# A graph network's tile loop: a third buffer for routed rows, keys copied by ScalarE, and a tile's sums made ahead of the second half's routing products

## The chip, the cores and the metric

The kernel runs on one core of one Trainium2 chip. The core has five engines with queues of their own: TensorE (PE in the rows; its weight loads are PEld), VectorE (DVE), ScalarE (ACT), GpSimd (POOL) and SyncE (SP, which issues DMAs). An engine works through its queue in order and waits on semaphores that others count up. The metric is device time in microseconds (us) of one execution; lower is better.

## The reference

Two layers of message passing over one graph of 6,250 nodes with 48 channels and 206,250 edges (100,000 in both directions, and one loop per node), sorted by destination:

```
x = layernorm(x + L0(x));  x = layernorm(x + L1(x))
L0:  out[col] += x[row] * dinv[row] * dinv[col]                  # dinv = 1/sqrt(degree)
L1:  gate  = silu(edge_attr @ W1.T + b1) @ W2.T + b2 + sum(emb[z[src]] * (emb[z[dst]] @ adaptW.T))
     msg   = gate * h[dst] * cos_cutoff(distance) * mult[dst]
     agg[src] += msg;  tot[src] += mult[dst];  out = layernorm(h + agg / tot) * gamma + beta
```

The first layer sums over edges of one destination, which stand side by side. The second sums by source, and the sources are spread over the whole graph.

## The kernel before

A first part counts degrees, builds a table of node rows and works out where each edge's message has to go. A last part reads the messages back by source and finishes both norms. Between them runs the tile loop, which this change is about: 101 tiles of 2,048 edges (16 columns of 128), and a software pipeline over them. Every engine runs the function `over_tiles` over a list of steps, each with a lag: in its iteration T an engine does a step with lag 4 for tile T-4. The order of the list is the order of the engine's queue. The loop body holds six iterations, so that each engine turns (branches back) once in six.

What happens to a tile, in the order of the lags on TensorE and ScalarE:

- GpSimd issues 16 indirect DMAs (`gather`, L719), each of which fetches 128 node rows; after them it issues the `scatter` of the tile six before (L727), which writes that tile's routed rows to memory. It may gather tile t once the sums of tile t-3 are made and its embeddings kept.
- TensorE makes the tile's sums for the first layer (`total`, L851, 16 products into the PSUM tile named `pwin`). ScalarE copies these sums out (`take_sums`, L899), and the tile's embeddings (`keep_emb`, L906).
- Every second tile VectorE runs `normalize` over the sums (a chain of small operations, L1117 to L1147), after which a window of 128 finished nodes is laid out by ScalarE (`window_high`, `window_middle`, and at the end `window_halves`, L941). I call an iteration with `normalize` a normalising one.
- Four iterations later TensorE does both layers of the edge network (`layer1`, L742; `layer2`, L754) and picks the destination rows out of the window (`pick`, L772). `pick(0)` waits for the one-hot of the destinations (`places`, VectorE, L1058), for the window, and for `taken`, the count of `take_sums`, since the sums lie in the same PSUM bank.
- VectorE makes the message (`logits`, `messages`) and splits it with ScalarE into three bf16 parts. It also makes the one-hots that route messages to places (`route_onehots`, L1095). TensorE then multiplies the two (`routes(0)` and `routes(1)`, L816, 56 products each, in five phases), and ScalarE copies each phase into `routed` (`put_routed`, L889).
- From iteration 51 on a share of the last part's work is done early. SyncE loads rows of finished buckets (`erows`), ScalarE copies their keys (`early_places`, tile `emine`, L982), VectorE makes one-hots of these (`early_onehots`, tile `eoh`, L1184) and TensorE sums them (`early_sum`, L837). In VectorE's queue `eoh` stands ahead of the second half's messages and of `places`.
- `rows_of_tile` (L801) on TensorE needs `step_at` (L1070), which stands in VectorE's queue behind `normalize`.

The order of the queues before, cut to the steps that count here:

```
TensorE: layer1(0) pick(0) layer2(0) pick(1) layer1(1) routes(0) early_sum layer2(1) rows_of_tile routes(1) ranks total
ScalarE: take_sums keep_emb silu(0) put_got(0) put_got(1) silu(1) put_routed(0) .. put_routed(1, phases 0 to 2)
         early_places window_middle put_middle(0) put_high(1) put_routed(1, the rest) window_halves put_middle(1)
```

## Time and profile before

| | us |
|---|---|
| median of three runs | 2958.45 |
| lowest and highest of them | 2950.31, 2959.36 |
| the profiled execution | 2955.32 |
| its span, from first to last instruction | 2953.5 |

| engine | busy us | share of the span |
|---|---|---|
| TensorE | 2258.0 | 76% |
| VectorE | 2431.3 | 82% |
| ScalarE | 1436.9 | 49% |
| GpSimd | 2034.2 | 69% |

In the 40 slices of the page the first four are the preparation, the last three or four the last part, and what lies between is the tile loop, from 241 to 2740 us. No engine is busy throughout in it, so the shares don't say what bounds the loop; the waits do, and they differ between its first and its second half.

### The profile page before, as it was taken

To read this page: it belongs to the slowest core of one execution; us is meant where nothing else is said; L and a number is where in the kernel's file an instruction comes from. 1 tells how busy PE (TensorE), PEld (TensorE's weight loads), DVE (VectorE), ACT (ScalarE), POOL (GpSimd) and SP (SyncE) were. 2 spreads that over 40 slices of the span, in tenths; PEclk is the share of its full clock that TensorE was granted. 3 is DMA by queue.
4 is the path that set the end of the run, shared out by engine and by line. 5 is a ranking of instruction groups with operands and counts; after the bars stand their busy time and mean duration, and the time that the engine had idled before them with its cause. 6 is when DMAs were issued, how large, how long until landed. Compare 5 with 4: busy or idle time off the path is not lost.

```text
span 2953.5 us, 73730 instructions
## 1 busy us (share of the span) xinstructions
PE 2258.0 (76%) x25909; PEld 1950.9 (66%) x25909; DVE 2431.3 (82%) x5426; ACT 1436.9 (49%) x3029; POOL 2034.2 (69%) x1852
## 2 busy tenths in 40 slices
PE   6980477888777787777777888788888888888675
PEld 5770366667566676666666677777777777777675
DVE  9994488778787787878888788888888888888798
ACT  7983244545454454544544444444444454545123
POOL 7505777777777777777777777777777777750255
PEclk9765689888888888988998888888888888889897
DMA  8405334444434444434455555444454544452895
GB/s 314 167 0 151 78 102 120 127 118 127 118 115 124 123 119 125 119 116 122 134 149 148 150 149 150 147 146 149 148 148 146 148 147 148 147 148 100 358 391 210
DMA packets 167528, 439.21 MB, mean 149 GB/s; under 512 B 85302, under 2 KB 85302, under 8 KB 147446
## 3 DMA queue, kind: packets, MB, share of 16 engines
q1 hardware_dynamic: 96266, 233.49, 23.7%
q0 software_dynamic: 67888, 194.98, 22.8%
q10 hardware_dynamic: 3004, 5.90, 0.6%
q8 instruction: 220, 3.60, 0.5%
q14 instruction: 150, 1.23, 0.1%
HBM read 291.23 MB, written 142.99 MB: 147 GB/s over the span
## 4 chain that ended last, share of the span: by engine, by line
POOL 36%; issue 18%; PE 17%; DVE 12%; DMA 6%; ACT 2%; DVEq 0%; POOLq 0%; ACTq 0%; SPq 0%
POOL slot L719 34%; DMA erows<-slots 5%; PE acc L1607 4%; PE route L816 4%; PE pwin L772 3%; DVE oh_r L1095 3%; POOL slots L727 2%; PE gate L754 2%; DVE eoh L1184 1%; PE pwin L837 1%; PE phid L742 1%; DVE val L1215 1%; DVE val L1212 1%; ACT routed L889 1%; DVE val L1219 1%
## 5 line engine op out<-in xcount | busy, mean ns | idle before, releaser
L719 POOL DMA_INDIRECT slot<-table,gidx x1616 | 1733.6, 1073 | 610.9 <-issue 610.0
L816 PEld LDWEIGHTS route<-parts,oh_r 128*128 128x128 bf16 x11312 | 780.1, 101 | 95.4 <-issue 70.0
L816 PE MATMUL route<-parts,oh_r 128*128 128x148 bf16 x11312 | 827.1, 234 | 3.4 <-DVE parts L1235 3.1
L1095 DVE TENSOR_SCALAR oh_r<-iota_r,spot 128x896 bf16<-128x896 f16 x1616 | 651.0, 463 | 78.7 <-PE route L816 67.3
L889 ACT ACTIVATE routed<-route 128x444 bf16<-128x444 f32 (+1 forms) x1010 | 508.7, 514 | 271.0 <-PE route L816 260.7
L772 PEld LDWEIGHTS pwin<-win,oh_t 128*128 128x128 bf16 x4848 | 283.7, 124 | 241.3 <-ACT ssum L899 127.1
L772 PE MATMUL pwin<-win,oh_t 128*128 128x80 bf16 (+1 forms) x4848 | 298.7, 237 | 137.5 <-ACT ssum L899 134.8
L851 PE MATMUL pwin<-slot,oh_d 128*128 128x144 bf16 x1616 | 146.6, 254 | 259.5 <-DMA slot<-table,gidx 228.6
L851 PEld LDWEIGHTS pwin<-slot,oh_d 128*128 128x128 bf16 x1616 | 135.9, 150 | 273.1 <-issue 149.9
L742 PE MATMUL phid<-attr,w 80*96 80x512 f32 x404 | 265.3, 744 | 48.5 <-issue 39.5
L754 PE MATMUL gate<-w,hid 97*128 97x96 f32 x1616 | 268.6, 319 | 2.0 <-ACT hid L877 1.9
L950 ACT ACTIVATE got<-pwin 128x640 f32<-128x640 f32 x202 | 142.3, 704 | 245.8 <-PE pwin L772 242.5
L754 PEld LDWEIGHTS gate<-w,hid 97*128 97x128 f32 x1616 | 242.4, 229 | 5.0 <-ACT hid L877 3.1
L963 ACT ACTIVATE parts<-val 128x384 bf16<-128x384 f32 x202 | 104.6, 518 | 261.6 <-DVE val L1219 261.6
L1201 DVE TENSOR_TENSOR prod<-kept,got 128x256 f32<-128x256 f32 x202 | 84.1, 416 | 172.0 <-ACT parts L956 167.4
L727 POOL DMA_INDIRECT slots<-routed,sidx x101 | 106.0, 1049 | 167.6 <-ACT routed L889 133.0
L327 ACT ACTIVATE by_col<-oh_hi 128x832 bf16<-128x832 bf16 x101 | 179.4, 1797 | 16.5 <-DVE oh_lo L467 12.7
L1607 PE MATMUL acc<-rows,onehot 128*128 128x147 bf16 x1785 | 137.7, 241 | 51.6 <-issue 35.8
L877 ACT ACTIVATE hid<-phid,b1c 96x512 f32<-96x512 f32 x202 | 137.4, 680 | 67.4 <-PE phid L742 64.7
L1607 PEld LDWEIGHTS acc<-rows,onehot 128*128 128x128 bf16 x1785 | 132.4, 144 | 56.9 <-issue 56.9
L1184 DVE TENSOR_TENSOR eoh<-number,emine 128x2048 bf16<-128x2048 bf16 x102 | 104.8, 1078 | 61.5 <-ACT emine L982 61.3
L1048 DVE TENSOR_TENSOR oh_d<-number,w 128x2048 bf16<-128x2048 bf16 x101 | 122.8, 1217 | 26.9 <-PE pwin L851 26.9
(228 smaller groups left out, 3297.1 us busy)
## 6 DMA issues: line engine op xcount, KB each, us to landing
rows<-slots SPq DMA_DIRECT2D x51, 1295.0 KB, 8.7
oh_t<-dst_row SPq DMA_DIRECT2D x101, 512.0 KB
erows<-slots SPq DMA_DIRECT2D x51, 777.0 KB
attr<-in_edge_attr SPq DMA_DIRECT2D x101, 320.0 KB
slots<-zeros SPq DMA_DIRECT2D x53, 518.0 KB
slot<-table,gidx POOLq DMA_INDIRECT x1616
table<-tab SPq DMA_DIRECT2D x3, 676.0 KB, 5.5
weight_t<-weights SPq DMA_DIRECT2D x101, 8.0 KB
```

The lines of the kernel that those rows point to most:

```text
L327: e.activation(by_col[:, s % OR], oh_hi[:, s % OR].rearrange("p b g -> p g b"), ACT.Copy).then_inc(laid, 1)
L719: e.indirect_dma_start(out=slot[:, s % (U // 2), g, :], out_offset=None, in_=table0, in_offset=bass.IndirectOffsetOnAxis(ap=gidx[:, s, g:g ...
L727: e.indirect_dma_start(out=perm, out_offset=bass.IndirectOffsetOnAxis(ap=sidx[:, s:s + 1], axis=0), in_=routed[:, s % 2, :], in_offset=Non ...
L742: e.matmul(phid[:, :], w1[:, :], attr[:, s % 2, 512 * m:512 * (m + 1)], start=True, stop=True).then_inc(hidden, 1)
L754: mm = e.matmul(gate[:, 2 * C * k:2 * C * (k + 1)], hid[:, P * c:P * (c + 1)], w2[:, :], start=True, stop=True)
L772: mm = e.matmul(pwin[:, g // 4, first:first + n], oh_t[:, s % 2, m * HC + g, :], win[:, s, AT[k]:AT[k] + n], start=(k == 0), stop=(k == 2) ...
L816: mm = e.matmul(route[:, (NPH * m + phase) % 2, RC * (j - a):RC * (j - a + 1)], oh_r[:, c, slot_of, :], parts[:, s % 2, c, :], start=(c == ...
L851: mm = e.matmul(sums, oh_d[:, s % 2, :, g], rows[:, g, :], start=(g == 0), stop=(g == G - 1))
L889: e.activation(routed[:, s % 2, RC * (HS * m + a):RC * (HS * m + b)], route[:, (NPH * m + phase) % 2, 0:RC * (b - a)], ACT.Copy).then_inc( ...
L950: e.activation(got[:, m].rearrange("p (b k) c -> p b k c", b=2), by_bank[:, :, :, 0:WX], ACT.Copy)
L1095: oh = e.tensor_scalar(oh_r[:, c], iota_r[:, :, :], spot[:, s % 2, c:c + 1], None, ALU.is_equal)
L1607: mm = e.matmul(acc[:, b % 2, 0:3 * MW], onehot[:, b % OS, :, c], rows[:, b % RS, c, 0:3 * MW], start=(c == 0), stop=(c == COLS - 1))
```

## The change

Five edits, which don't depend on each other:

1. `routed` gets three buffers in place of two (`RB = 3`), and with it three semaphores `scattered`. `put_routed` of a tile waits for the scatter of the tile three before, not two.
2. The copy of the keys into the parts leaves VectorE (`keys`, one copy of 128x16 a tile) for ScalarE, which makes it in `put_got(0)`. `split_ok` counts two a tile, not three.
3. TensorE does `total` right behind `rows_of_tile`, ahead of `routes(1)` and `ranks`.
4. ScalarE does `take_sums` and `keep_emb` in the same iteration as `total`, behind the first three phases of `put_routed(1)` and ahead of `early_places`, and not at the start of the next iteration.
5. `normalize` starts its inverse root with three operations, two of which are waited for, in place of four that are all waited for.

(A wait on a memset before the loop goes too.)

```
-        scattered = [sem(f"scattered{s}") for s in range(2)]
+        scattered = [sem(f"scattered{s}") for s in range(RB)]
...
-            routed = sb("routed", [P, 2, ROW], BF16, ph)
+            routed = sb("routed", [P, RB, ROW], BF16, ph)
...
-                        e.wait_ge(split_ok, 3 * t + m + 2)
+                        e.wait_ge(split_ok, 2 * t + m + 1)
...
                                (early_sum, 6, EARLY_FROM), (layer2(1), 4), (rows_of_tile, 4),
-                               (routes(1), 5), (ranks, 3), (total, 0))
+                               (total, 0), (routes(1), 5), (ranks, 3))
...
-                        if m == 0 and since(i, s, 2):
-                            e.wait_ge(scattered[s % 2], 16 * pair_of(i, s))
+                        if m == 0 and since(i, s, RB):
+                            e.wait_ge(scattered[s % RB], 16 * (U // RB * i + s // RB))
...
+                        if m == 0:
+                            e.activation(parts[:, s % 2, :, RC - 1], key16[:, bass.ds((U * i + s) * G, G)], ACT.Copy)
...
-                    over_tiles(e, NT, U, (take_sums, 1), (keep_emb, 1), (silu(0), 4), (put_got(0), 4), (put_got(1), 4), (silu(1), 4),
+                    over_tiles(e, NT, U, (silu(0), 4), (put_got(0), 4), (put_got(1), 4), (silu(1), 4),
...
-                               (put_routed(1, 0, 3), 5), (early_places, 5, EARLY_FROM), (window_middle, 1), (put_middle(0), 4),
+                               (put_routed(1, 0, 3), 5), (take_sums, 0), (keep_emb, 0),
+                               (early_places, 5, EARLY_FROM), (window_middle, 1), (put_middle(0), 4),
...
-                    done(e.tensor_scalar(ve, mv[:, 1:2], EPS, None, ALU.add))
-                    done(e.tensor_scalar(nh, ve, -0.5, None, ALU.mult))
-                    done(e.tensor_scalar(c.bitcast(I32), ve.bitcast(I32), 1, None, ALU.logical_shift_right))
-                    done(e.tensor_scalar(root.bitcast(I32), c.bitcast(I32), -1.0, float(MAGIC), ALU.mult, ALU.add))
+                    e.tensor_scalar(ve, mv[:, 1:2], EPS, None, ALU.add)
+                    done(e.tensor_scalar(nh, mv[:, 1:2], EPS, -0.5, ALU.add, ALU.mult))
+                    done(e.tensor_scalar(root.bitcast(I32), ve.bitcast(I32), -0.5, float(MAGIC), ALU.mult, ALU.add))
...
-                def keys(i, s):
-                    t = U * i + s
-                    if since(i, s, 2):
-                        wait_apart(e, routing, 2 * NPH * (t - 1), passed)
...
-                    e.tensor_copy(parts[:, s % 2, :, RC - 1], key16[:, bass.ds(t * G, G)]).then_inc(split_ok, 1)
...
-                    over_tiles(e, NT, U, (spots, 5), (keys, 5), (logits(0), 5), (onehots, 0), (messages(0), 5), (normalize, 2), (steps_of_groups, 5),
+                    over_tiles(e, NT, U, (spots, 5), (logits(0), 5), (onehots, 0), (messages(0), 5), (normalize, 2), (steps_of_groups, 5),
```

On TensorE, in an iteration of the second half of the loop, from `rows_of_tile` (tile `rank`) to the first `pick` of the next iteration; `route` is the output of `routes(1)`, `pwin<-slot` is `total` and `pwin<-win` is `pick(0)`. Before:

```order
L801 MATMUL rank<-delta_t,step_at 128x1
...
L816 MATMUL route<-parts,oh_r 128x148 [waits rows_ok_f]
...
L787 MATMUL rank<-oh_b,lowered 128x512 [waits sx,placed,ohb]
...
L844 ISA [waits gathered0]
L848 ISA [waits taken,ohd]
L851 MATMUL pwin<-slot,oh_d 128x144 [waits got_ok]
L851 MATMUL pwin<-slot,oh_d 128x144 x15
L742 MATMUL phid<-attr,w 96x512 [waits hid_sb,attr_in1]
...
L772 MATMUL pwin<-win,oh_t 128x83 [waits got_ok,taken]
```

The same place with the change (lines are those of the changed file):

```order
L802 MATMUL rank<-delta_t,step_at 128x1
...
L845 ISA [waits gathered0]
L849 ISA [waits taken,ohd]
L852 MATMUL pwin<-slot,oh_d 128x144 [waits got_ok]
L852 MATMUL pwin<-slot,oh_d 128x144 x15
...
L817 MATMUL route<-parts,oh_r 128x148 [waits rows_ok_f]
...
L788 MATMUL rank<-oh_b,lowered 128x512 [waits sx,placed,ohb]
...
L743 MATMUL phid<-attr,w 96x512 [waits hid_sb,attr_in1]
...
L773 MATMUL pwin<-win,oh_t 128x83 [waits got_ok,taken]
```

The sums and their wait for the gathers now stand between `rows_of_tile` and `routes(1)`; between the sums and the next `pick(0)`, which still waits for `taken`, lie `routes(1)`, `ranks` and `layer1(0)`.

On ScalarE, around the copies of the second half's routed rows (`routed`), in an iteration without `normalize`; `emine` is `early_places`, `ssum` is `take_sums`, `kept` is `keep_emb`, and `hid` is the first step of the next iteration. Before:

```order
L889 ACTIVATE routed<-route 128x444 [waits routing] x3
L982 ACTIVATE emine<-erows 128x21 [waits erows_in]
L971 ACTIVATE parts<-val 128x8x48 [waits rested_f]
L963 ACTIVATE parts<-val 128x8x48 [waits val_ok]
L889 ACTIVATE routed<-route 128x444 [waits routing]
L889 ACTIVATE routed<-route 128x296 [waits routing]
L971 ACTIVATE parts<-val 128x8x48 [waits rested_f]
L899 ACTIVATE ssum<-pwin 128x144 [waits halved,summed_f]
L906 ACTIVATE kept<-slot 128x512 [waits gate_used]
L877 ACTIVATE hid<-phid,b1c 96x512 [waits gated,hidden]
```

The same place with the change:

```order
L889 ACTIVATE routed<-route 128x444 [waits routing] x3
L899 ACTIVATE ssum<-pwin 128x144 [waits halved,summed_f]
L906 ACTIVATE kept<-slot 128x512 [waits gate_used]
L984 ACTIVATE emine<-erows 128x21 [waits erows_in]
L973 ACTIVATE parts<-val 128x8x48 [waits rested_f]
L965 ACTIVATE parts<-val 128x8x48 [waits val_ok]
L889 ACTIVATE routed<-route 128x444 [waits routing]
L889 ACTIVATE routed<-route 128x296 [waits routing]
L973 ACTIVATE parts<-val 128x8x48 [waits rested_f]
L877 ACTIVATE hid<-phid,b1c 96x512 [waits gated,hidden]
```

The two copies have moved from behind the last step of the iteration to ahead of `emine`.

## Rows read from the trace of the kernel before

**Rows 1.** Stretches (start:end): busy us of engines, granted clock, DMA share, GB/s.

```profile
398.80:1567.80 1169.00, 909.85 (x10505) 775.48 (x10505) 954.66 (x2366) 571.54 (x1284) 909.91 (x851) 0.87 0.42 124
1593.40:2654.90 1061.50, 873.20 (x9850) 757.56 (x9848) 896.28 (x2158) 507.87 (x1187) 781.03 (x731) 0.85 0.50 147
...
310.60:352.90 42.30, 16.47 (x118) 11.25 (x119) 17.00 (x46) 7.88 (x18) 32.59 (x32) 0.58 0.33 82
```

**Rows 2.** The line of `take_sums`, near 1593 and near 2655 us.

```profile
L899 ACT ACTIVATE ssum<-pwin x1: 291/291/291, 1593.4 to 1593.4; 128x144 f32<-128x144 f32 x1
...
L899 ACT ACTIVATE ssum<-pwin x1: 267/267/267, 2654.9 to 2654.9; 128x144 f32<-128x144 f32 x1
```

**Rows 3.** Waits, 1593 to 2655 us: total us, times, longest.

```profile
PE pwin L772 <- ACT ssum L899: 126.1, 41, 4.4
...
POOL slots L727 <- ACT routed L889: 62.0, 20, 21.8
...
DVE eoh L1184 <- ACT emine L982: 55.0, 26, 6.5
...
ACT emine L982 <- DMA erows<-slots: 41.6, 31, 5.3
...
PE rank L801 <- DVE step_at L1070: 26.8, 17, 4.4
...
ACT ssum L899 <- issue: 11.9, 7, 2.6
```

**Rows 4.** Timeline of TensorE: start, us, operation, and the idle time before it.

```profile
2113.09 1.19 PE L851 MATMUL pwin<-slot,oh_d 128*128 128x144 bf16 x16
2114.12 1.04 PE L742 MATMUL phid<-attr,w 80*96 80x512 f32 x2
2119.45 1.82 PE L772 MATMUL pwin<-win,oh_t 128*128 128x83 bf16 x24 [4.28 <-ACT ssum L899]
...
2125.78 3.86 PE L816 MATMUL route<-parts,oh_r 128*128 128x148 bf16 x56
```

**Rows 5.** Timeline of ScalarE, the same iteration and the next.

```profile
2110.56 0.54 ACT L889 ACTIVATE routed<-route 128x444 bf16<-128x444 f32 x1 [0.27 <-PE route L816]
...
2117.85 0.82 ACT L941 ACTIVATE win<-win 64x243 bf16<-64x243 bf16 x2
...
2119.13 0.27 ACT L899 ACTIVATE ssum<-pwin 128x144 f32<-128x144 f32 x1
...
2119.82 0.67 ACT L877 ACTIVATE hid<-phid,b1c 96x512 f32<-96x512 f32 x1
...
2136.33 0.24 ACT L982 ACTIVATE emine<-erows 128x21 bf16<-128x21 bf16 x1 [1.04 <-DMA erows<-slots]
```

**Rows 6.** Timeline of VectorE, the same iterations.

```profile
2104.49 0.15 DVE L1135 TENSOR_SCALAR small<-mv 128x1 f32<-128x1 f32 x1
...
2105.24 0.22 DVE L1140 SCALAR_TENSOR_TENSOR small<-small 128x1 f32<-128x1 f32 x1
...
2113.04 2.06 DVE L1184 TENSOR_TENSOR eoh<-number,emine 128x2048 bf16<-128x2048 bf16 x2
...
2122.93 0.18 DVE L1173 COPY parts<-key 128x16 bf16 x1
2123.00 0.41 DVE L1201 TENSOR_TENSOR prod<-kept,got 128x256 f32<-128x256 f32 x1
...
2136.72 2.10 DVE L1184 TENSOR_TENSOR eoh<-number,emine 128x2048 bf16<-128x2048 bf16 x2 [1.98 <-ACT emine L982]
```

**Rows 7.** Timeline of TensorE at `rows_of_tile`, another normalising iteration.

```profile
2353.43 0.37 PE L801 MATMUL rank<-delta_t,step_at 52*128 x2 [3.33 <-DVE step_at L1070]
2353.76 5.46 PE L816 MATMUL route<-parts,oh_r 128*128 128x148 bf16 x56
```

**Rows 8.** Stretches again: behind the wait for `take_sums`, and in rows 7.

```profile
2119.50:2125.20 5.70, 5.70 (x57) 5.37 (x58) 5.63 (x13) 2.32 (x5) 4.48 (x5) 0.50 0.59 214
...
2354.00:2357.30 3.30, 3.30 (x29) 3.30 (x28) 3.26 (x11) 1.36 (x3) 2.69 (x3) 0.50 0.93 262
```

More of the change, by code:

```diff
@@ L63 @@
 OR = 3
+RB = 3
 DEEP = 2048
@@ L618, in tile_programs @@
              hidden, hid_sb, ranked, placed, routing, rows_ok, picked, got_ok, gated, own, gate_used,
-             val_ok, high, rested, mid, split_ok, stepped, group_rows, ones_ok) = (
+             val_ok, high, rested, mid, split_ok, stepped, group_rows) = (
                 sem(n) for n in ("sx", "ohd", "ohb", "oht", "ohr", "summed_f", "taken", "halved", "chain",
@@ L623, in tile_programs @@
                                      "got_ok", "gated", "own", "gate_used", "val_ok", "high", "rested_f",
-                                     "mid", "split_ok", "stepped", "group_rows", "ones_ok"))
+                                     "mid", "split_ok", "stepped", "group_rows"))
             erows_in, ecopied, emade, esummed, emb_kept = (
@@ L697, in early_rows @@
                     if isinstance(v, int) and v == 0:
-                        for par in range(2):
-                            e.wait_ge(scattered[par], 16 * ((EARLY_FROM - 3 - par) // 2 + 1))
+                        for k in range(RB):
+                            e.wait_ge(scattered[k], 16 * ((EARLY_FROM - 3 - k) // RB + 1))
                     else:
@@ L727, in scatter @@
                     e.indirect_dma_start(out=perm, out_offset=bass.IndirectOffsetOnAxis(
-                        ap=sidx[:, s:s + 1], axis=0), in_=routed[:, s % 2, :], in_offset=None
-                        ).then_inc(scattered[s % 2], 16)
+                        ap=sidx[:, s:s + 1], axis=0), in_=routed[:, s % RB, :], in_offset=None
+                        ).then_inc(scattered[s % RB], 16)
                 with when(e, 1):
@@ L861, in tensor @@
                 with when(e, 1):
-                    e.wait_ge(ones_ok, 1)
                     e.wait_ge(a_own, W_PUT)
@@ L888, in step @@
                             e.wait_ge(routing, NPH * (2 * t + m) + phase + 1)
-                            e.activation(routed[:, s % 2, RC * (HS * m + a):RC * (HS * m + b)],
+                            e.activation(routed[:, s % RB, RC * (HS * m + a):RC * (HS * m + b)],
                                          route[:, (NPH * m + phase) % 2, 0:RC * (b - a)], ACT.Copy
@@ L1076, in put_rows @@
                     if since(i, s, U):
-                        e.wait_ge(scattered[s % 2], 16 * (pair_of(i, s) - U // 2 + 1))
+                        e.wait_ge(scattered[s % RB], 16 * (U // RB * (i - 1) + s // RB + 1))
                     e.wait_ge(group_rows, t + 1)
@@ L1091, in step @@
                         else:
-                            e.wait_ge(split_ok, 3 * t + 2)
+                            e.wait_ge(split_ok, 2 * t + 1)
                         for half in range(2):
@@ L1165, in less_second @@
                                     ).then_inc(win_l, 1)
-                def keys(i, s):
-                    t = U * i + s
-                    if since(i, s, 2):
-                        wait_apart(e, routing, 2 * NPH * (t - 1), passed)
-                    if not since(i, s, 1):
-                        e.wait_ge(weights_out, 16)
-                    e.tensor_copy(parts[:, s % 2, :, RC - 1], key16[:, bass.ds(t * G, G)]).then_inc(split_ok, 1)
                 def early_onehots(i, s):
@@ L1245, in done @@
                     e.wait_ge(v, steps[0])
-                e.memset(hid[2 * C:2 * C + 1, :], 1.0).then_inc(ones_ok, 1)
+                e.memset(hid[2 * C:2 * C + 1, :], 1.0)
                 e.wait_ge(dst_at, 16)
@@ L1557, in sync @@
                 if fits:
-                    for parity in range(2):
-                        e.wait_ge(scattered[parity], 16 * ((NT - parity + 1) // 2))
+                    for k in range(RB):
+                        e.wait_ge(scattered[k], 16 * ((NT - k + RB - 1) // RB))
                     for b in range(NB):
@@ L1574, in gpsimd @@
                 if fits:
-                    for parity in range(2):
-                        e.wait_ge(scattered[parity], 16 * ((NT - parity + 1) // 2))
+                    for k in range(RB):
+                        e.wait_ge(scattered[k], 16 * ((NT - k + RB - 1) // RB))
                 e.memset(expo[:, :], -0.5).then_inc(shifted, 1)
@@ L1693, in vector @@
                 if fits:
-                    for parity in range(2):
-                        e.wait_ge(scattered[parity], 16 * ((NT - parity + 1) // 2))
+                    for k in range(RB):
+                        e.wait_ge(scattered[k], 16 * ((NT - k + RB - 1) // RB))
                     for a in range(0, COLS, G):
```

## The prediction

> **What bounds the kernel now.** I read the stretches of the tile loop first, then the waits of its second half, then the timelines of single iterations.
>
> Between 398.8 and 1567.8 us GpSimd did 851 operations, which at 17 a tile are 50 tiles, so 1169 / 50 = 23.38 us a tile. It was busy for 909.9 us; the rest, 259.1 us, is 0.30 us ahead of each operation, and that is the ordinary gap between two of them [rows 1]. So GpSimd issues without a pause, and in this half nothing else counts. From 1593.4 to 2654.9 us, with 731 operations (43 tiles), a tile takes 1061.5 / 43 = 24.69 us, and GpSimd's gap grows to 0.38 us: 58 us are lost, and the waits have them, as 62.0 us in which a scatter waits for ScalarE's copies of the routed rows [rows 1 to 3]. Here, where the early rows have been added, the three computing engines set the pace. TensorE's largest wait is 126.1 us in 41 times for `take_sums` ahead of `pick(0)`; VectorE's is 55.0 us for `emine` [rows 3].
>
> Two kinds of iteration alternate. In a normalising one VectorE works without idle time up to `eoh` at 2113.04; in the other one it waits 1.98 us for `emine`, which waited 1.04 us for its rows from memory [rows 5, 6]. That chain starts at `pick(0)`: picks, `layer2`, `routes(0)`, `early_sum`, `routes(1)`, the copies, `emine`, `eoh`, the second messages, `places`, the next `pick(0)`. So three things decide: what VectorE saves in a normalising iteration, how much sooner `pick(0)` starts in the other, and how much later `emine` comes.
>
> The sum is made against the profiled execution: 2955.3 us, which is 3.1 us under the median of the three runs and within them.
>
> **The change part by part.**
>
> The third buffer. No wait of ScalarE for a scatter is among the waits of 1593 to 2655 us; what `put_routed` waits for is TensorE. Cost and gain 0.
>
> The first half. The gathers stay the bound, and the sums, wherever they stand on TensorE, wait for the gathers as before. Behind a late `total` now also queue `routes(1)`, and on ScalarE `take_sums`, `emine` and the last copies of the tile, for which the scatter waits. That scatter stands behind the next 16 gathers, 22 us later, so it is covered; if that cover were gone the cost would be what the scatter waits. What VectorE no longer does may help the gathers: where VectorE was busy 17.0 of 42.3 us, 32 gathers took 42.3 us, 21.15 a tile without a scatter; at 954.7 of 1169 us a tile takes 23.38 with one, some 22.1 without [rows 1]. That is about 0.9 us for 10.6 us more of VectorE's work a tile. The edits take away some 0.25 us a tile: 50 x 0.02 = 1 us. I take -1.
>
> The keys. On VectorE the copy takes 0.18 us, but the next instruction starts 0.07 us after it [rows 6]: -0.07 an iteration, where VectorE is the bound. On ScalarE it falls between the two copies of `put_got(0)`; VectorE's `logits` wait for these only now and then, so 0 (up to +0.1 an iteration if that cover is gone).
>
> The inverse root. Four steps took from 2104.49 to 2105.24, 0.19 each [rows 6]. Two remain waited for, and I allow 0.13 for the third: 0.50 in place of 0.75. With the keys -0.32 us in a normalising iteration.
>
> `total` and `take_sums` moved. Ahead of `emine` there are now the 16 products of `total`, 2114.12 - 2113.09 = 1.03 us [rows 4], and the two copies on ScalarE, 2119.82 - 2119.13 = 0.69 us [rows 5]: +1.72 us. In a normalising iteration the third copy of routed rows ended at 2111.10, `eoh` follows the start of `emine` by 0.39 (2136.33 to 2136.72), and `eoh` came at 2113.04 [rows 5, 6]: the slack is 1.55. So `emine` becomes the last to arrive, 0.17 late, and of the 0.32 saved 0.15 is left.
>
> In the other iterations `pick(0)` no longer waits for `take_sums`. What is late next is the window: `window_halves` ended at 2118.67, `pick(0)` began at 2119.45 [rows 4, 5]: -0.78. Then +1.72 ahead of `emine`, of which the 1.04 us that it waited for its rows takes up as much: -0.10 each. That most of these iterations look like the sampled one is an estimate from the 31 waits of 41.6 us for these rows [rows 3].
>
> At the turns of the loop, seven in this stretch, ScalarE came to `take_sums` late by 11.9 us in all, 1.7 each [rows 3]. That goes too, but TensorE turns at the same place and the longer way to `emine` takes some back. Bounds 0 and -1.7; I take -0.4 each.
>
> A cold TensorE. Its waits for `step_at` are 26.8 us in 17 times, the longest 4.4 [rows 3]; as an estimate that is a dozen of about 1 and five of about 3. After 3.33 us of idle time the granted clock was 0.50 of full, the 1.2 GHz level, and the 56 products of `routes(1)` took 5.46 us, not 3.86 [rows 4, 7, 8]. Three of the five phases are 36 products, 1.03 us later, which uses up most of the slack of 1.55; `total` at that clock is 0.4 us dearer. There `eoh` comes 1.72 + 1.03 + 0.4 - 1.55 = 1.6 later, less 0.32: +1.3 each.
>
> The sum:
>
> ```
> first half                                        -1.0
> normalising iterations, 17 x -0.15                -2.6
> normalising iterations behind a cold clock, 5 x 1.3   +6.5
> other iterations, 21 x -0.10                      -2.1
> turns, 7 x -0.4                                   -2.8
>                                                   -2.0   ->  2953.3 us
> ```
>
> After 2654.9 us no sums are made; there and in the last part I count nothing.
>
> **The rivals.**
>
> First, TensorE's clock recovers, and it is faster. The stretch behind the 4.28 us wait ran at a granted clock of 0.50 [rows 4, 8]. With 0.78 us less to wait here, and the waits for the window shorter elsewhere too, TensorE may stay at 2.4 GHz through the picks. From `pick(0)` to `routes(0)` it took 6.33 us (2119.45 to 2125.78); by the ratio of 5.46 to 3.86 it would be 4.5, so -1.8 us in each of 21 iterations: -38, and 2915 us. In half of them it is 2934. The floor is the pace of the gathers, 43 x (24.69 - 23.38) = 56 us less, 2899. Against it: about 3.5 us of idle time remain in the sampled case, and 3.33 us were enough for a drop in rows 7.
>
> Second, the new wait decides, and it is slower. TensorE starts `pick(0)` sooner, so it comes sooner to `rows_of_tile` and waits there longer for `step_at`, which VectorE gives no sooner than by 0.32 us. If that idle time grows to some 3 us in every normalising iteration, each pays +1.3: 22 x 1.3 - 2.1 - 2.8 - 1 = +22.7, so 2978 us. It decides from the point at which the slack of 1.55 us ahead of `eoh` is gone, and 1.72 us already fill it. For it speaks that VectorE has no idle time there; against it, that most of the waits for `step_at` are short today.
>
> Third, GpSimd profits more than the slope says. If the removed operations kept it off by their whole length, the first half would gain 0.25 x 50 = 13 us: 2941. The Trainium skill says as much ("SBUF — State Buffer", "Who interferes with whom"): copies and tensor_scalar operations of VectorE can take a pair of ports shared with GpSimd for the whole instruction, and GpSimd then can't write its descriptors. The trace agrees only so far as the 0.9 us for 10.6 us of work, a twelfth of that; no row here shows a single gather held up by a copy of keys.
>
> That the change does nothing at all is within the forecast: the buffer has no wait to remove, and 1.72 us against 0.78 + 1.04 is a draw.
>
> **How the numbers follow.** A measurement of this kernel can't tell less than about 0.3%, 9 us, from no change: faster is below 2949.6, slower above 2967.3. My forecast with its own range of 2944 to 2963 has 0.45, of which 0.03 lie below 2949.6. The clock that recovers has 0.30, the wait that decides 0.20, GpSimd 0.05. So faster 0.03 + 0.30 + 0.05 = 0.38, same 0.42, slower 0.20. The range runs from 2914, which holds the first rival unless the gathers become the bound, to 2980, just past the second.
>
> **What would show it.** In the profile after, GpSimd's gap before 1568 us should be 0.30 us as before, and 23.3 to 23.4 us a tile. TensorE's wait for `take_sums` ahead of `pick(0)` should be gone, with a wait for the window or for `places` in its place, some 3 us long. VectorE's wait for `emine` should be there in normalising iterations too. If `pick(0)` is found at full clock, the first rival holds; if `routes(1)` is found at half clock in most normalising iterations, the second. A tile time in the second half off 24.5 to 24.8 us would make the forecast wrong.

## The result and the profile after

The changed kernel takes 3005.24 us (median of 4 runs, 2995.98 to 3012.61) against 2958.9 us: a ratio of 1.0162, 95% interval 1.0138 to 1.0186. It is slower by 1.6%; the forecast was 2953 us, 0.1% faster, in a range from 2914 to 2980, so the time lies outside the range. The profiled execution has a span of 2994.2 us, 40.7 us more than the one of before, and is the fastest of the four.

Where the 40.7 us lie can be read from the starts of the gathers and the ends of the sums. The tiles are counted from 0. The 7th tile's gathers start 0.5 us later. From there to the 57th tile's gathers ("the first half" from here on) 1188.8 us pass in place of 1169.0: +19.8. From these gathers' start to the end of their sums +4.4. From there to the 100th tile's sums ("the second half") 1070.1 in place of 1057.1: +13.0. To the last scatter +3.3, and the rest -0.3.

The same stretches as in [rows 1], of the changed kernel (start:end and length, then busy us of PE, PEld, DVE, ACT, POOL, granted clock, DMA share, GB/s):

```profile
399.30:1588.10 1188.80, 925.17 (x10484) 807.07 (x10485) 942.16 (x2279) 564.43 (x1334) 929.77 (x850) 0.86 0.43 121
...
1618.10:2688.20 1070.10, 888.85 (x9851) 765.97 (x9849) 881.12 (x2086) 503.33 (x1226) 784.33 (x727) 0.85 0.49 146
```

In the first half GpSimd makes the same 850 issues as before (the 851st of [rows 1] begins as the stretch ends) and is busy 19.9 us longer. Its groups in that stretch (line, operation, count, busy us, mean ns, idle time ahead), first of the changed kernel:

```profile
L720 POOL DMA_INDIRECT slot<-table,gidx x800 | 868.7, 1086 | 243.8 <-issue 242.3 <-ACT routed L889 1.5
L728 POOL DMA_INDIRECT slots<-routed,sidx x50 | 61.1, 1221 | 15.2 <-issue 15.2
```

and of the kernel before:

```profile
L719 POOL DMA_INDIRECT slot<-table,gidx x801 | 859.6, 1073 | 244.1 <-issue 244.1
L727 POOL DMA_INDIRECT slots<-routed,sidx x50 | 51.2, 1025 | 15.2 <-issue 15.2
```

The idle time is the same 259 us, 0.30 ahead of each operation. GpSimd waits for nothing new; each operation itself takes longer. What lies beside a long one is seen in the timeline of GpSimd and VectorE, here of the changed kernel (start, length, engine and line, operation; lines of other engines left out):

```profile
445.20 0.94 POOL L720 DMA_INDIRECT slot<-table,gidx  x1 [0.30 <-issue]
...
446.45 3.00 POOL L728 DMA_INDIRECT slots<-routed,sidx  x1 [0.30 <-issue]
446.55 0.57 DVE L1056 TENSOR_TENSOR oh_b<-number,bkt 128x816 bf16<-128x816 bf16 x1
...
447.05 3.31 DVE L1098 TENSOR_SCALAR oh_r<-iota_r,spot 128x896 bf16<-128x896 f16 x8
...
449.75 1.08 POOL L720 DMA_INDIRECT slot<-table,gidx  x1 [0.30 <-issue]
...
465.55 2.38 POOL L720 DMA_INDIRECT slot<-table,gidx  x1 [0.30 <-issue]
465.59 2.92 DVE L1098 TENSOR_SCALAR oh_r<-iota_r,spot 128x896 bf16<-128x896 f16 x7
```

(Rows with x7 show seven of the eight comparisons; the eighth lies behind the stretch that is shown.) An operation that issues in 0.94 us takes 3.00 or 2.38 us where the 8 comparisons of `route_onehots` (L1098) run beside it. Before, the longest near this place took 1.94:

```profile
484.27 2.92 DVE L1095 TENSOR_SCALAR oh_r<-iota_r,spot 128x896 bf16<-128x896 f16 x7
...
484.69 1.94 POOL L719 DMA_INDIRECT slot<-table,gidx  x1 [0.30 <-issue]
```

The Trainium skill ("SBUF — State Buffer", "Who interferes with whom") has the rule: a tensor_scalar of VectorE can take the port pair that it shares with GpSimd, whoever issues first keeps it for the whole instruction, and the other is blocked. The trace agrees in so far as a GpSimd issue is held. It differs in two points: the issue is held over several comparisons in a row, and it is held although it began first (at 446.45, the row at 447.05).

In the second half the waits that answer to [rows 3] are these (engine and line waiting, what for, us in total, times, longest):

```profile
ACT routed L889 <- PE route L817: 163.2, 267, 3.2
...
DVE eoh L1178 <- ACT emine L984: 88.2, 43, 4.1
PE pwin L773 <- ACT win L941: 61.1, 20, 4.2
POOL slots L728 <- ACT routed L889: 57.1, 20, 7.1
...
PE rank L802 <- DVE step_at L1073: 38.2, 22, 4.4
PE pwin L773 <- issue: 34.6, 16, 2.4
...
PE pwin L773 <- DVE oh_t L1061: 16.4, 7, 2.7
...
PE gate L755 <- ACT hid L877: 7.8, 17, 0.8
...
ACT emine L984 <- DMA erows<-slots: 4.9, 5, 1.4
```

The wait of `pick(0)` for `take_sums` is gone, as forecast, and waits for the window and for `places` (tile `oh_t`) are there. With 34.6 us for which the profile names no engine, `pick(0)` still waits 112.1 us, in place of 126.1 [rows 3]. And VectorE now waits for `emine` in all 43 iterations, 88.2 us, where it waited in 26 of them, 55.0 us [rows 3]. The granted clock of the stretch is 0.85, as in [rows 1].

### The profile page after: what moved, and what is told of

It reads as the page before. It is cut to its first block, busy times and chain, and to the rows that moved or that the text cites. A ratio compares the mean times of both kernels' runs of the same rounds, so it can differ in the third digit from the quotient of the medians.

```text
span 2994.2 us, 73227 instructions
## 1 busy us (share of the span) xinstructions
PE 2279.9 (76%) x25909; PEld 1988.5 (66%) x25909; DVE 2404.6 (80%) x5274; ACT 1424.6 (48%) x3130; POOL 2060.9 (69%) x1852
## 4 chain that ended last, share of the span: by engine, by line
POOL 26%; PE 24%; issue 18%; DVE 16%; ACT 4%; DMA 3%; DVEq 0%; ACTq 0%; POOLq 0%; SPq 0%
POOL slot L720 25%; PE route L817 9%; PE acc L1601 4%; PE pwin L852 3%; DVE oh_r L1098 3%; PE pwin L773 2%; PE gate L755 2%; DVE eoh L1178 2%; DVE val L1209 2%; DMA erows<-slots 1%; POOL slots L728 1%; PE phid L743 1%; PE pwin L838 1%; DVE val L1206 1%; DMA slot<-table,gidx 1%
## 5 line engine op out<-in xcount | busy, mean ns | idle before, releaser
L720 POOL DMA_INDIRECT slot<-table,gidx x1616 | 1751.5, 1084 | 611.8 <-issue 610.3
L817 PEld LDWEIGHTS route<-parts,oh_r 128*128 128x128 bf16 x11312 | 820.6, 104 | 99.9 <-issue 74.7
L817 PE MATMUL route<-parts,oh_r 128*128 128x148 bf16 x11312 | 858.1, 239 | 3.5 <-DVE parts L1229 3.1
L1098 DVE TENSOR_SCALAR oh_r<-iota_r,spot 128x896 bf16<-128x896 f16 x1616 | 648.0, 461 | 70.7 <-PE route L817 59.7
L773 PEld LDWEIGHTS pwin<-win,oh_t 128*128 128x128 bf16 x4848 | 265.9, 118 | 229.2 <-issue 211.6
L773 PE MATMUL pwin<-win,oh_t 128*128 128x80 bf16 (+1 forms) x4848 | 282.6, 230 | 142.1 <-ACT win L941 78.3
L852 PE MATMUL pwin<-slot,oh_d 128*128 128x144 bf16 x1616 | 174.8, 283 | 223.7 <-DMA slot<-table,gidx 192.5
L852 PEld LDWEIGHTS pwin<-slot,oh_d 128*128 128x128 bf16 x1616 | 152.7, 155 | 229.3 <-DMA slot<-table,gidx 126.8
L743 PE MATMUL phid<-attr,w 80*96 80x512 f32 x404 | 243.0, 686 | 34.9 <-issue 25.7
L1221 DVE TENSOR_TENSOR val<-val,parts 128x384 f32<-128x384 f32 x202 | 111.0, 550 | 151.9 <-ACT parts L965 151.9
L328 ACT ACTIVATE by_col<-oh_hi 128x832 bf16<-128x832 bf16 x101 | 178.3, 1795 | 17.2 <-DVE oh_lo L468 15.5
L802 PE MATMUL rank<-delta_t,step_at 52*128 (+1 forms) x202 | 43.4, 282 | 148.1 <-DVE step_at L1073 148.1
```

What stands on the lines that cost most here:

```text
L328: e.activation(by_col[:, s % OR], oh_hi[:, s % OR].rearrange("p b g -> p g b"), ACT.Copy).then_inc(laid, 1)
L720: e.indirect_dma_start(out=slot[:, s % (U // 2), g, :], out_offset=None, in_=table0, in_offset=bass.IndirectOffsetOnAxis(ap=gidx[:, s, g:g ...
L743: e.matmul(phid[:, :], w1[:, :], attr[:, s % 2, 512 * m:512 * (m + 1)], start=True, stop=True).then_inc(hidden, 1)
L773: mm = e.matmul(pwin[:, g // 4, first:first + n], oh_t[:, s % 2, m * HC + g, :], win[:, s, AT[k]:AT[k] + n], start=(k == 0), stop=(k == 2) ...
L817: mm = e.matmul(route[:, (NPH * m + phase) % 2, RC * (j - a):RC * (j - a + 1)], oh_r[:, c, slot_of, :], parts[:, s % 2, c, :], start=(c == ...
L852: mm = e.matmul(sums, oh_d[:, s % 2, :, g], rows[:, g, :], start=(g == 0), stop=(g == G - 1))
```

## The experiments

Two questions: which of the edits makes the loss, and why. Theory A: the order does, in the first half by shifting VectorE's rows of comparisons against GpSimd's issues, which are held while such a row runs (theory P), in the second by putting `total` and `take_sums` ahead of `emine`. Rival B: the small edits do, above all the copy of keys on ScalarE. All kernels ran beside the kernel before on their chip. This table stands for them all; the lengths are of each one's profiled execution, and the last column is the mean of GpSimd's issues in the first half, from the starts and ends of its operations.

| kernel | ratio to before, 95% | first half, us | second half, us | mean issue, us |
|---|---|---|---|---|
| before | 1 | 1169.0 | 1057.1 | 1.070 |
| changed | 1.0162 (1.0138 to 1.0186) | 1188.8 | 1070.1 | 1.094 |
| e_order | 1.0129 (1.0086 to 1.0173) | 1190.0 | 1074.3 | 1.095 |
| e_emine_first | 1.0084 (1.0056 to 1.0112) | 1195.2 | 1050.2 | 1.101 |
| e_pe_only | 1.0034 (1.0005 to 1.0063) | 1174.2 | 1064.5 | 1.077 |
| e_rest | 0.9938 (0.9917 to 0.9959) | 1180.3 | 1040.4 | 1.084 |
| e_rest_two | 0.9950 (0.9928 to 0.9971) | 1170.3 | 1044.8 | 1.072 |
| e_root | 0.9994 (0.9968 to 1.0020) | 1179.3 | 1053.8 | 1.083 |
| e_keys | 0.9968 (0.9945 to 0.9990) | 1164.8 | 1054.7 | 1.066 |
| e_sums_end | 0.9909 (0.9878 to 0.9940) | 1168.8 | 1044.4 | 1.070 |
| e_pause2 | 1.0120 (1.0091 to 1.0150) | 1150.5 | 1102.1 | 1.049 |
| e_nopause | 1.0326 (1.0297 to 1.0356) | 1255.9 | 1046.7 | 1.173 |
| b_sums_end | 0.9863 (0.9799 to 0.9927) | 1151.4 | 1049.4 | 1.050 |
| b_rest8 | 0.9815 (0.9759 to 0.9870) | 1141.8 | 1033.7 | 1.039 |

**e_order**, the order alone on the kernel before:

```diff
-  (routes(1), 5), (ranks, 3), (total, 0))
+  (total, 0), (routes(1), 5), (ranks, 3))
...
-  over_tiles(e, NT, U, (take_sums, 1), (keep_emb, 1), (silu(0), 4), ...
+  over_tiles(e, NT, U, (silu(0), 4), ...
-  (put_routed(1, 0, 3), 5), (early_places, 5, EARLY_FROM), ...
+  (put_routed(1, 0, 3), 5), (take_sums, 0), (keep_emb, 0), (early_places, 5, EARLY_FROM), ...
```

> The kernel before with the two changes of order alone: total ahead of routes(1) on TensorE, take_sums and keep_emb behind put_routed(1, 0, 3) on ScalarE. Two buffers of routed rows, keys on VectorE and the long inverse root stay. Theory A (the order carries the loss): about 3005 us, 2998 to 3012, a ratio to before of 1.013 to 1.019, and the 16th tile's gathers start some 12 us later than before. Rival B (the loss comes from the small edits, above all the copy of keys between ScalarE's copies of picked rows): 2960 to 2975 us. If the third buffer hides part of what the order costs, more than 3012 us.

Measured 2996.66 us, 1.3 below theory A's range. The ratio of 1.0129 is most of the loss, and its interval takes in the changed kernel's 1.0162; both halves lose as the changed kernel's do (+21.0 and +17.2 us).

**e_rest**, the changed kernel with those lines put back:

> The changed kernel with the order of before on TensorE and ScalarE; third buffer, keys on ScalarE and the shorter inverse root stay. Theory A: 2945 to 2960 us, no slower than before, since nothing but some 0.25 us of VectorE's work a tile has gone. Rival B: 2980 us or more.

Measured 2940.35 us, faster than before by 0.6%, and 5 us below theory A's range. So the order makes the loss and the rest is a gain; rival B falls. From e_rest to the changed kernel the second half grows by 29.7 us. The first half of its profiled execution is still 11.3 us longer than before; what that is stands further down.

**e_pe_only**, the changed kernel with ScalarE's lines of before and TensorE's new order:

> The changed kernel with take_sums and keep_emb back at the start of ScalarE's next iteration; only TensorE keeps total ahead of routes(1). If TensorE's place of total makes the loss (routes(1) stands behind the gathers in the first half, 1.03 us of products ahead of emine in the second): 2993 to 3010 us. If ScalarE's queue makes it (emine, put_high(1) and the last copies behind take_sums): 2950 to 2965 us.

Measured 2969.09 us, between the two. The second half is 24.1 us longer than e_rest's: `total` ahead of `routes(1)` costs, and without the moved `take_sums` nothing comes back, because `pick(0)` still waits for it (136.4 us in 43 times). The first half, at 1174.2 us, has no such loss as the changed kernel's. That one comes with ScalarE's place of `take_sums`; this place with TensorE's old order was not run.

**e_emine_first**, the changed kernel with `emine` ahead of the two copies:

```diff
-  (take_sums, 0), (keep_emb, 0), (early_places, 5, EARLY_FROM),
+  (early_places, 5, EARLY_FROM), (take_sums, 0), (keep_emb, 0),
```

> The changed kernel with early_places ahead of take_sums on ScalarE, so that emine waits only for the 1.03 us of total and no longer for the 0.69 us of the two copies. If the second half's 13 us are the longer way to emine: 5 to 10 us of them come back, 2995 to 3000 us, and VectorE's wait for emine falls from 88 to about 65 us; the first half, where no emine is, stays at its loss. If they are something else (the clock, the picks): 3005 us as the changed kernel.

Measured 2977.71 us. The second half is 19.9 us shorter than the changed kernel's, twice what was expected, and the time is below the 2995 to 3000 us expected. The wait for `emine` falls to 71.3 us in 33 times:

```profile
DVE eoh L1178 <- ACT emine L984: 71.3, 33, 4.4
...
PE pwin L773 <- ACT win L941: 49.8, 17, 4.1
```

The first half keeps its loss, so it has nothing to do with the early rows.

**e_pause2** and **e_nopause** test theory P by the stop that VectorE makes within the row of comparisons. Both are the changed kernel; 2 parts of 4 comparisons become 4 of 2 (k = 4) or 1 of 8 (k = 1):

```diff
-  for half in range(2):
-      for c in range(HC * m + HC // 2 * half, HC * m + HC // 2 * (half + 1)):
+  for part in range(k):
+      for c in range(HC * m + HC // k * part, HC * m + HC // k * (part + 1)):
           oh = e.tensor_scalar(oh_r[:, c], ...)
       oh.then_inc(ohr, 1)
-      if half == 0:
-          e.wait_ge(ohr, 2 * (2 * t + m) + 1)
+      if part < k - 1:
+          e.wait_ge(ohr, k * (2 * t + m) + part + 1)
```

> The changed kernel with VectorE stopping after every 2 of the 8 comparisons of a half's route_onehots (for its own last one), where it stops after the 4th only. Theory P (in the first half a GpSimd issue that falls under this row of comparisons is held until VectorE pauses): issues of 2.4 to 3.0 us are gone, none over about 2.0, the mean of the issues between 400 us and the 57th tile falls from 1.094 to 1.05 to 1.07 us, and the first half gets 20 to 35 us shorter; the second half gets up to 15 us longer by the pauses themselves (6 more a tile at some 0.06 us). Rival (GpSimd loses a fixed share of all VectorE's work): the mean of the issues stays at 1.09 and the first half as long as before.

> The changed kernel with no stop among the 8 comparisons of a half's route_onehots. Theory P: the longest issues grow from 3.0 to some 4 us, and the mean of the issues between 400 us and the 57th tile rises from 1.094 to 1.11 or more, 15 us or more for the first half, if as many issues are caught as now; fewer may be caught. Rival: nothing changes there. The second half gains 43 x 2 x 0.06 = 5 us at most.

Measured 2995.36 and 3053.73 us. More stops make the first half 38.3 us shorter, fewer make it 67.1 us longer. The stops cost VectorE time; no engine's work is different otherwise. GpSimd's groups in the first half, with more stops:

```profile
L720 POOL DMA_INDIRECT slot<-table,gidx x801 | 838.6, 1047 | 244.2 <-issue 241.8 <-ACT routed L889 1.8 <-DVE sidx L1082 0.6
L728 POOL DMA_INDIRECT slots<-routed,sidx x50 | 53.7, 1074 | 15.2 <-issue 15.2
```

and without one:

```profile
L720 POOL DMA_INDIRECT slot<-table,gidx x801 | 933.6, 1166 | 244.1 <-issue 242.6 <-ACT routed L889 1.2 <-DVE sidx L1082 0.3
L728 POOL DMA_INDIRECT slots<-routed,sidx x50 | 64.2, 1283 | 15.2 <-issue 15.2
```

The single issue shows the cause. Without a stop, from the timeline of GpSimd and VectorE:

```profile
455.73 5.44 POOL L720 DMA_INDIRECT slot<-table,gidx  x1 [0.30 <-issue]
...
455.81 0.57 DVE L1056 TENSOR_TENSOR oh_b<-number,bkt 128x816 bf16<-128x816 bf16 x1
...
456.31 2.98 DVE L1098 TENSOR_SCALAR oh_r<-iota_r,spot 128x896 bf16<-128x896 f16 x8
459.20 0.20 DVE L1082 TENSOR_SCALAR sidx<-rank,iota_p 128x1 int32<-128x1 f32 x1
459.33 0.19 DVE L1158 TENSOR_TENSOR hm<-hm,win 128x48 f32<-128x48 f32 x1
459.45 0.54 DVE L1221 TENSOR_TENSOR val<-val,parts 128x384 f32<-128x384 f32 x1
459.92 0.41 DVE L1195 TENSOR_TENSOR prod<-kept,got 128x256 f32<-128x256 f32 x1
460.37 0.42 DVE L1198 TENSOR_REDUCE logit<-prod 128x8 f32<-128x256 f32 x1
...
461.47 1.31 POOL L720 DMA_INDIRECT slot<-table,gidx  x1 [0.30 <-issue]
```

With a stop after every two:

```profile
443.60 2.21 POOL L720 DMA_INDIRECT slot<-table,gidx  x1 [0.30 <-issue]
...
444.17 3.62 DVE L1098 TENSOR_SCALAR oh_r<-iota_r,spot 128x896 bf16<-128x896 f16 x8
446.12 0.95 POOL L720 DMA_INDIRECT slot<-table,gidx  x1 [0.31 <-issue]
```

An issue that begins some 0.6 us ahead of the row takes 5.44 us with no stop, 3.00 with one (the scatter shown above) and 2.21 with three. Its end fits the first wait of VectorE for its own result: in the first case there is none before `logit` (460.37), behind the row. For that reason the 4 us expected without a stop were too few, as the 2.0 expected with three were (the longest is 2.26).

The other issues fit too. In the first halves, those of 1.55 us and more beside a row end nearly all at the same time behind the start of the row, whenever they began: at 1.25 to 1.26 us with a stop after each comparison (7 issues in b_rest8, below), at 1.62 to 1.66 after every two (all 26), at 2.34 to 2.40 after the fourth (all 30 of the changed kernel, 18 of 20 before), and mostly at 4.7 to 4.9 without a stop (25 of 36, each 0.78 to 0.83 behind the start of `logit`). Each time that is some 0.8 us behind the start of the first operation after VectorE's stop. No fixed share of VectorE's work gives such ends, so the rival of e_pause2 falls. In the second half the price is the other way: 32.0 us more with the stops (0.74 a tile), 23.4 less without (5 at most were expected), though the issues are long there too. The 32.0 are twice what was expected, which counted six more stops a tile at 0.06 us. There are four more, and a row grew from 3.22 to 3.58 us in the mean, so each costs 0.18.

**e_sums_end** keeps TensorE's order of before and puts the sums behind the last copies of the tile:

```diff
-  over_tiles(e, NT, U, (take_sums, 1), (keep_emb, 1), (silu(0), 4), ...
+  over_tiles(e, NT, U, (silu(0), 4), ...
-  (put_high(1), 4), (put_routed(1, 3, NPH), 5), (window_halves, 1),
+  (put_high(1), 4), (put_routed(1, 3, NPH), 5), (take_sums, 0), (keep_emb, 0), (window_halves, 1),
```

> The third buffer, keys on ScalarE and the short inverse root, with TensorE's order of before (total last) and take_sums and keep_emb behind the last put_routed of ScalarE's own iteration, ahead of window_halves. If TensorE's wait for take_sums ahead of pick(0) was ScalarE's queue (it stood behind put_middle(1) of the iteration before): the wait goes, nothing is put ahead of emine, and the second half is 10 to 25 us shorter than with take_sums in the next iteration: 2915 to 2935 us. If the other waits (places, the window) take its place: 2940 us, as that kernel.

Measured 2933.28 us, not to be told from e_rest: the intervals overlap, and the second half is 4.0 us longer. Of the wait for `take_sums` (113.3 us in e_rest) 45.9 us are left and 53.7 us for the window have come in:

```profile
PE pwin L773 <- ACT win L941: 53.7, 16, 4.6
PE pwin L773 <- ACT ssum L899: 45.9, 18, 3.6
```

So that wait was cover, not cost: what stands behind it is nearly as late.

**e_rest_two** is e_rest with `RB = 2`:

> As the kernel that has the order of before with third buffer, keys on ScalarE and short inverse root (2940 us), but with two buffers of routed rows. If the third buffer does nothing, as forecast: 2940 us within 8. If the buffer is what that kernel gained (a scatter late by the loop's turns no longer stops ScalarE): 2950 to 2958 us.

Measured 2945.19 us; the intervals overlap, so the third buffer does nothing that can be told.

**e_root** and **e_keys** are the kernel before with one small edit each (the shorter start of the inverse root; the copy of keys in `put_got(0)` on ScalarE, its step on VectorE gone):

> The kernel before with the shorter start of the inverse root alone. Forecast: 0.16 to 0.25 us less in each of 22 normalising iterations of the second half, 4 to 6 us, within what a measurement can tell: 2953 us. If it carries the gain of the two small edits (13 to 17 us in the second half): 2942 to 2946 us.

> The kernel before with the copy of keys on ScalarE alone. Forecast: 0.07 us less in each of 43 iterations of the second half, 3 us: 2955 us. If it carries the gain of the two small edits: 2942 to 2946 us; if the copy between ScalarE's two copies of picked rows delays VectorE's logits: 2960 us or more.

Measured 2954.5 us (no difference) and 2944.2 us (0.3% faster, just clear of 1). The inverse root alone carries nothing that can be told. The copy of keys lies where it was expected if it carries the gain: 8.9 of the 15 us by which the medians of e_rest and e_rest_two lie below that of the kernel before. The profiled executions don't show where: the second half is 12 to 17 us shorter in e_rest and e_rest_two, but 3.3 and 2.4 in e_root and e_keys, and each of these two profiled executions is the longest of its ten.

**b_sums_end** and **b_rest8** put the two findings together: no changed order on TensorE, and stops in the first half. In the loop that has the early steps, `STAGE[0]` is 1:

```diff
+  parts_of = 1 if STAGE[0] else 8          # b_sums_end: 2 if STAGE[0] else 4
-  for half in range(2):
+  for part in range(parts_of):
...
-      oh.then_inc(ohr, 1)
+      oh.then_inc(ohr, 8 // parts_of)
```

> A version meant to beat both: the kernel with take_sums behind the last put_routed of its own iteration (2933 us), and VectorE stops after every 2 comparisons of route_onehots up to the turns of the loop in which early rows are added, and after the 4th behind that. By theory P the first half (7th to 57th tile's gathers) falls from 1169 to about 1150 us and the second stays at about 1045 us, so 2910 to 2920 us. If the pauses gave so much only at the changed kernel's beat of the two engines: 2930 us.

> The order of before with third buffer, keys on ScalarE and short inverse root (2940 us), and VectorE stops after each comparison in the first half, and not at all among the 8 in the second. Theory P: no issue over 1.6 us in the first half, its length 1135 to 1150 us. In the second half the issues are held longer (1.12 us in the mean, as in the changed kernel without the stop), which at 17 x (1.12 + 0.31) = 24.3 us a tile is the pace of that half already: 1040 to 1050 us, no gain. Together 2905 to 2920 us.

Measured 2919.98 and 2902.02 us, the first within what was expected and the second 3 us below. b_rest8 beats both kernels, by 1.9% the one before. Its first half is as expected (its longest issue there is 1.97 us, not 1.6), and its second half is at 1033.7 us better than expected. GpSimd's issues there have a mean of 1.09 us, not 1.12, so its pace is not reached:

```profile
399.90:1541.70 1141.80, 909.24 (x10506) 767.79 (x10505) 1001.92 (x2295) 579.59 (x1337) 882.74 (x851) 0.89 0.42 127
...
1567.90:2601.60 1033.70, 856.97 (x9848) 741.17 (x9848) 870.38 (x2085) 509.71 (x1223) 793.00 (x730) 0.87 0.49 151
```

## Why the prediction was wrong

**The first half, forecast -1.0 us, measured +19.8.** That GpSimd's issues bound it was right, that the moved sums bring no new wait there too. GpSimd's gap is still 0.30 us, but a tile takes 23.78 us, not the 23.3 to 23.4 named as a sign. The step that failed is the slope "0.9 us for 10.6 us more of VectorE's work a tile". It priced VectorE by how much it does. What counts is when, and whether VectorE came to its row without a wait. Of the 50 rows of `route_onehots(0)` in the first half, 32 before and 39 after start right behind `oh_b` (446.55 in the rows above), without a wait between. All issues of 1.55 us and more beside a row lie beside these (20 before, 30 after); none lies beside the rows that VectorE had to wait for, those of `route_onehots(1)` among them, which all begin after a wait. Of the 30, 8 began some 0.6 us ahead of the row, 19 right at it and 3 within it. Issues with VectorE idle beside them have a mean of 0.946 us before and 0.947 after. What the issues beside rows right behind `oh_b` take beyond 0.945 us each adds up to 30.6 us before and 52.6 after: +22.0 us, the whole loss.

Which of the edits sets the beat is shown: the three kernels in which `take_sums` stands in the middle of ScalarE's own iteration (changed, e_order, e_emine_first) have 19 issues of 2.4 us each in the first half and lose 20 to 26 us; before there are 5, and in e_pe_only, e_rest, e_rest_two and e_sums_end 1 or none. Another 7 or 8 of 2.9 to 3.0 us are in all of these but before and e_order, so they come with the small edits, and with the inverse root among them: e_root has 6 by itself, e_keys none. The 11.3 us of e_rest's first half are something else: its issues beside such rows cost less than before (26.2 us), and those beside `oh_d` (VectorE, one comparison of 128x2048 a tile) 33.2 us in place of 23.8. How the beat is set is in part argued. In the changed kernel VectorE waits for `put_high`, which stands behind `take_sums`, which waits for the gathers (waits of the first half, us in total, times, longest):

```profile
DVE val L1221 <- ACT parts L965: 140.6, 22, 10.1
...
DVE oh_r L1098 <- PE route L817: 8.2, 6, 1.9
```

Before, it waited as long behind the same engine, but at `logits`, and more often for TensorE ahead of a row:

```profile
DVE prod L1201 <- ACT parts L956: 138.8, 23, 7.8
DVE oh_r L1095 <- PE route L816: 16.0, 16, 2.3
```

The rows that start right behind `oh_b` go with it: 39 to 43 of 50 in the three kernels, 32 before, 21 to 23 in e_pe_only, e_rest, e_rest_two and e_sums_end. So in both VectorE starts again at a fixed time behind the end of a tile's gathers, but with another step, and its row meets another issue: the 19 of e_order all belong to every second tile, and there to the last four of its 16 gathers. Neither the offset nor its sign could be read ahead from the trace of before. That there was a risk could: the rows of 1.94 us were there. The third rival named the mechanism and looked at it from the wrong side, as time that removed operations give back.

**Normalising iterations of the second half, forecast 17 x -0.15 and 5 x +1.3, measured dearer.** Forecast for the 17 were 0.17 late and 0.32 saved; over all 22 that is +0.18 us each. In means over 20 iterations before and 19 after, from one `eoh` to the next (us, read from the starts of `eoh`, `pick(0)`, `rows_of_tile` and `emine`):

| | eoh to pick(0) | to rows_of_tile | to emine | to eoh | sum |
|---|---|---|---|---|---|
| normalising, before | 5.76 | 13.77 | 4.52 | 0.94 | 25.00 |
| normalising, after | 4.49 | 14.55 | 6.09 | 0.39 | 25.52 |
| other, before | 6.91 | 12.20 | 4.78 | 0.39 | 24.28 |
| other, after | 5.90 | 12.95 | 5.32 | 0.39 | 24.56 |

The table gives +0.52 and +0.28 us. It leaves out iterations at the ends of the half, and times 22 and 21 it would give 17.3 us, more than the 13.0 measured. Over the same 43 iterations in both kernels, from `eoh` to `eoh`, it is +0.34 us for a normalising one (21) and +0.08 for another (22), 8.7 us in all. So the table is good for the place of the loss and not for its size.

`emine` comes 1.57 us later behind `rows_of_tile`, near the 1.72 forecast. The slack that was to take it up was put at 1.55 us, from one iteration [rows 5, 6]. Its mean is 0.94 - 0.39 = 0.55 us, and in 10 of 21 normalising iterations before there was none. This is the term that was mis-sized: 1.57 - 0.55 = 1.02 late, of which 0.49 comes back, as `rows_of_tile` comes that much earlier behind `eoh` (0.40 of it with VectorE's `step_at`). That `pick(0)` starts 1.27 us sooner gives nothing by itself, as TensorE then waits for `step_at`: that wait grew from 26.8 [rows 3] to 38.2 us. The count of cold iterations was too small as well: of the 21, those with `routes(1)` over 4.2 us went from 6 to 9, and from 25.98 to 26.98 us each in the mean, while the rest went from 24.70 to 24.24. So the loss of this kind lies in the iterations with a cold TensorE: there are more of them, and each costs more.

**The other iterations, forecast -0.10 us each, measured +0.08 (+0.28 in the table).** The wait for `emine`'s rows took up the longer way as forecast (41.6 us [rows 3] to 4.9 us): +0.54 in place of +0.68. `pick(0)` is 1.01 us sooner, more than the 0.78 forecast. But 0.75 of it is lost again before `rows_of_tile`, 0.26 between the two picks and 0.36 between `pick(1)` and `routes(0)`. The step that failed is that an earlier `pick(0)` moves the whole chain by as much. The trace shows what did not move with it. `layer2(0)` now waits for ScalarE's first `hid`, 0.23 us in the mean of these iterations (7.8 us in 17 times in the stretch above, a wait that the half had not before). And the granted clock rises later in TensorE's work: `layer1(1)`, which follows the picks, ran at about half clock (1.2 GHz) in 1 of 20 such iterations before and in 9 of 20 after, and takes 1.63 us in place of 1.31; `routes(0)` takes 3.99 in place of 3.86. Together that is 0.68 of the 0.75 us. No run tried either by itself. Against e_rest, which has the same small edits and the old order, the costs over these 43 iterations are +0.25 (24.15 to 24.40) for another and +0.99 us (24.42 to 25.41) for a normalising one; e_pe_only and e_emine_first show that both the 1.03 us of `total` and the 0.69 us of the copies are in it, and that they do not simply add up.

**The rest of the sum.** The third buffer at nothing: right within what can be told (0.9938 and 0.9950). The keys and the inverse root: forecast 22 x 0.32 = 7 us in the second half, measured 12 to 17 for both together in the profiled executions. The root saves a little more than allowed, as its four steps of 0.75 us became 0.46 in the mean of all 51 (0.25 allowed, 0.29 saved). Where the rest of the gain comes from is open; by e_keys' median the copy of keys has a share. The clock, first rival: not the decider. The granted clock of the second half is 0.85 in both kernels, and in the other iterations `pick(0)` ran at half clock in 20 of 20 before and 19 of 20 after. The wait that decides, second rival: its sign and its place (a later `eoh`) are right for the second half, 13.0 us in place of 23.7 for its iterations. Its mechanism is right in part: the cold iterations carry the loss of the normalising ones, but they are 9 of 21, not most, and `eoh` waits in all iterations. What the turns of the loop gave was not read by itself. Outside the two halves the sum had nothing, and 7.7 us came: the +4.4 from the 57th tile's gathers to the end of its sums goes with TensorE's new order (28.8 to 36.3 us in the six kernels with it, 24.8 to 28.4 in the eight others); the +3.3 behind the last sums was not followed up.

What stays open: one profiled execution stands for each kernel, and executions of one kernel differ (e_rest 2926.83 to 2955.63 us, its profiled one the longest). First halves within some 10 us of each other are therefore not told apart here; the changed kernel's +19.8, the +21 to +26 of its two companions and the -38 and +67 of the stops are.

## What to carry to other kernels

Where GpSimd's issues set the pace, look at the distribution of their lengths, not at their mean: here a few that took two or three times the usual stood beside rows of VectorE's operations begun without a wait and with few stops, and copies moved on a third engine moved such a row onto them. A stop within the row (a wait for the row's own result) freed them here, and belongs only in the stage that GpSimd bounds; the other stage paid for it. And take the slack ahead of a wait from all iterations of its kind, as a mean or by how often the wait is there, since one sampled iteration made 1.55 us of 0.55.

## What the runs showed of the hardware

A GpSimd issue was held past a row of eight VectorE comparisons to the next time that VectorE waited, 5.44 us for an issue that takes 0.94 alone; stops as short as those of e_pause2 (a row of 3.62 us in place of 2.98) were enough to let it through. Only rows that VectorE began without a wait held issues so: beside any other row no issue of any kernel's first half took over 1.59 us. In the changed kernel nine issues began 0.58 to 0.60 us ahead of a row of `route_onehots(0)`: the eight ahead of a row right behind `oh_b` took 2.94 to 3.00 us, the one ahead of a row that VectorE had waited for took 0.99. The 20 that began 0.31 to 0.55 us ahead of a row of `route_onehots(1)`, before which VectorE always waits, took 1.10 to 1.33.

A single comparison of another kind held issues too: those that began 0.04 to 0.9 us behind the start of `oh_d` (1.22 us, a tensor_tensor operation) ended 2.03 us behind it, before and after.

Executions of the same kernel differ by up to 1.2% here (2932.01 to 2967.12 us for the kernel before, on one chip). In some the shorter time has the higher granted clock (e_rest: 0.854 in the shortest, 0.838 in the longest), in e_root both ends have 0.841. Why they differ is open.
